# Layer 2's transposed h by way of DRAM and VectorE, its self product added in place, and the RMS factor spread with ones

## The diff under test

h of layer 2 is written to DRAM by pairs of row tiles (`h_store`), read back in the same 32 x 32 blocks as the adjacency, and transposed by VectorE's block transpose as four more units (16 to 19) of the adjacency's ring of two buffers; the relu is applied as it is split. The degree no longer multiplies h: the neighbour product alone is made (`w`), divided by the degree and given its bias in PSUM (`degmul`), and the self product is accumulated onto that (`ws`). The GpSimd step `hs` and the TensorE step `ht` are gone; the norms that overwrite y wait for the stores. The RMS factor is split into two parts, put on diagonals, and spread by two products with a 128 x 128 tile of ones instead of two with the identity. The order lists of all engines are new. `v_u` of layer 0 now lies over part of `adj_lo`.

```diff
+                    if n < 2 * NT:
+                        rows = adj_d[g, c * HALF:(c + 1) * HALF, m * P:(m + 1) * P]
+                    else:
+                        c, d = divmod(n - 2 * NT, ND)
+                        for pair in (2 * c, 2 * c + 1):
+                            sp.wait_ge(h_out[pair], 16 * (g + 1))
+                        rows = h_rows[c * HALF:(c + 1) * HALF, d * P:(d + 1) * P]
...
+                elif kind == "h_store":
+                    pair = step[1]
+                    if g > 0:
+                        sp.wait_ge(turn_ok, upto(g - 1, UNITS, UNITS))
+                    sp.wait_ge(y_ok, upto(g, 3 * NT, NT + 2 * pair + 2))
+                    sp.dma_start(h_rows[pair * CH:(pair + 1) * CH, :].rearrange("(t p) d -> p t d", p=P),
+                                 y[:, 2 * pair % TH:2 * pair % TH + 2, :]).then_inc(h_out[pair], 16)
...
-                elif kind == "hs":
...
-                    for t in (2 * pair, 2 * pair + 1):
-                        nc.gpsimd.tensor_scalar(hs[:, t % 2, :], y[:, t % TH, :], 0.0, deg[:, 1, t:t + 1],
-                                                ALU.max, ALU.mult).then_inc(hs_ok, 1)
...
-                    nc.scalar.activation(ht_hi[:, d, :], bank(RING[d]), ACT.Copy).then_inc(ht_hi_ok, 1)
+                    nc.scalar.activation(ht_hi[:, d, :], turned[:, n % 2, :], ACT.Relu).then_inc(ht_hi_ok, 1)
...
                     if L == 2 and half == 1:
-                        dve.wait_ge(hs_ok, upto(g, NT, t - TH + 1))
+                        dve.wait_ge(h_out[(t - TH) // 2], 16 * (g + 1))
                     if L == 3 and half == 0:
-                        dve.wait_ge(hs_ok, upto(g, NT, TH + t + 1))
+                        dve.wait_ge(h_out[(TH + t) // 2], 16 * (g + 1))
...
-                    nc.vector.tensor_tensor(ht_lo[:, d, :], bank(RING[d]), f(ht_hi[:, d, :]), ALU.subtract).then_inc(ring_free, 1)
+                    nc.vector.scalar_tensor_tensor(out=ht_lo[:, d, :], in0=turned[:, n % 2, :], scalar=0.0, in1=f(ht_hi[:, d, :]),
+                                                   op0=ALU.max, op1=ALU.subtract).then_inc(adj_ok, 1)
...
-                    for q in range(2):
-                        last = nc.vector.tensor_scalar(rms_rows[:, q, :], ident[:, :], 0.0, rms[:, q:q + 1], ALU.mult, ALU.add)
-                    last.then_inc(rms_rows_ok, 1)
+                    hi, lo = rms_split[:, 0:2], rms_split[:, 2:4]
+                    nc.vector.tensor_copy(hi, rms).then_inc(rms_hi_ok, 1)
+                    dve.wait_ge(rms_hi_ok, upto(g, NC, c + 1))
+                    nc.vector.tensor_tensor(lo, rms, f(hi), ALU.subtract).then_inc(rms_lo_ok, 1)
+                    dve.wait_ge(rms_lo_ok, upto(g, NC, c + 1))
+                    nc.vector.tensor_tensor(diag_of(g), ident[:, :].unsqueeze(1).broadcast_to([P, 4, P]),
+                                            f(rms_split[:, :]).unsqueeze(2).broadcast_to([P, 4, P]), ALU.mult).then_inc(rms_rows_ok, 1)
...
-                elif kind == "ht":
...
-                        for q in range(2):
-                            at = slice((2 * second + q) * P, (2 * second + q + 1) * P)
-                            last = nc.tensor.transpose(bank(RING[d])[:, at], hs[:, q, d * P:(d + 1) * P], ident[:, :])
-                    last.then_inc(ht_mm, 1)
...
-                                three(o, ht_hi[:, d, at], ht_lo[:, d, at], wb_hi[:, d, :], wb_lo[:, d, :], d == 0, False)
-                                last = three(o, pt_hi[:, d, at], pt_lo[:, d, at], wb_hi[:, ND + d, :], wb_lo[:, ND + d, :], False, d == ND - 1)
+                                last = three(o, pt_hi[:, d, at], pt_lo[:, d, at], wb_hi[:, ND + d, :], wb_lo[:, ND + d, :],
+                                             q == 0 and d == 0, False, skip=True)
...
+                elif kind == "ws":
...
+                    pe.wait_ge(scaled_p_ok, upto(g, TH, 2 * c + p + 1))
+                    for q in range(2):
+                        o = bank(RING[p])[:, q * D:(q + 1) * D]
+                        at = slice((2 * p + q) * P, (2 * p + q + 1) * P)
+                        for d in range(ND):
+                            last = three(o, ht_hi[:, d, at], ht_lo[:, d, at], wb_hi[:, d, :], wb_lo[:, d, :], False, d == ND - 1, skip=True)
+                    last.then_inc(ws_mm, 1)
...
-                    for q in range(2):
-
-                        last = nc.tensor.matmul(bank(hid_of(g, c)[1][1])[:, q * P:(q + 1) * P], rms_rows[:, q, :], ident[:, :], start=True, stop=True)
-                    last.then_inc(bcast_mm, 1)
+                    o = bank(hid_of(g, c)[1][1], CH)
+                    nc.tensor.matmul(o, ones_r[:, :], diag_of(g)[:, 0:2, :], start=True, stop=False)
+                    nc.tensor.matmul(o, ones_r[:, :], diag_of(g)[:, 2:4, :], start=False, stop=True).then_inc(bcast_mm, 1)
```

More of the change, by code:

```diff
@@ L64, in gnn_stack @@
         ident = sb("ident", [P, P])
-        ones = sb("ones", [P, 1])
+        ones, ones_r = sb("ones", [P, 1]), sb("ones_r", [P, P], f32r)
         bias1, bias2, bias3 = (sb(n, [P, D]) for n in ("bias1", "bias2", "bias3"))
@@ L69, in gnn_stack @@
         epsilon_col, eps_ident = sb("epsilon_col", [P, 1]), sb("eps_ident", [P, P])
-        adj_hi, adj_lo = sb("adj_hi", [P, NT, N], f32r), sb("adj_lo", [P, NT, N], f32r)
+        adj_hi = sb("adj_hi", [P, NT, N], f32r)
+        with ExitStack() as over:
+            sb("before_v_u", [P, NT * N - 2 * D], scope=over)
+            v_u = sb("v_u", [max(nodes * per_tile for nodes, per_tile, _ in SPACES), 2, D], scope=over)
+        adj_lo = sb("adj_lo", [P, NT, N], f32r)
         blocks = sb("blocks", [P, 4, HALF])
@@ L128, in gnn_stack @@
         hid = sb("hid", [P, NH, CH])
-        sq_sum, sq = sb("sq_sum", [P, CH]), sb("sq", [P, 2, CH])
+        sq_sum = sb("sq_sum", [P, CH])
+        with ExitStack() as over:
+            sq = sb("sq", [P, 2, CH], scope=over)
+        diag = sb("diag", [P, 4, P], f32r)
         act_hi, act_lo = sb("act_hi", [P, 2, 2, CH], f32r), sb("act_lo", [P, 2, 2, CH], f32r)
[L131 to L134, removed]
+        fixed = sb("fixed", [P, 2, P])
+        rms_cols = sb("rms_cols", [P, 4])
+        msq, rms = rms_cols[:, 0:2], rms_cols[:, 2:4]
+        rms_split = sb("rms_split", [P, 4], f32r)
         def f(view):
@@ L173, in gnn_stack @@
         y_ok, h_hi_ok, h_ok = sem("y_ok"), sem("h_hi_ok"), sem("h_ok")
-        hs_ok = sem("hs_ok")
+        scaled_p_ok, ws_mm, h_out = sem("scaled_p_ok"), sem("ws_mm"), [sem(f"h_out{p}") for p in range(NT // 2)]
         agg_mm = sem("agg_mm")
@@ L265, in gnn_stack @@
[L265 to L283, removed]
+                aggr.3.6@0 h_lo.3.2@0 turn.1@-1 rms_rows.3@1 fix_lo.4@0 norm.3.4@0 h_lo.3.3@0 norm.3.5@0 fix_lo.5@0
@@ new lines, in gnn_stack @@
+                scale.3.0@1 norm.3.6@0 norm.3.7@0 h_lo.3.4@0 h_lo.3.5@0 scale.3.1@1 scale.3.2@1 bn.1.0@-1 result.2@1
+                h_lo.3.6@0 scale.3.3@1 adj_lo.0@-1 h_lo.3.7@0 turn.2@-1 act_lo.3.0@1 adj_lo.1@-1 turn.3@-1 adj_lo.2@-1
+                ac_hi.0@0 adj_lo.3@-1 aggr.1.0@-1 ac_lo.0@0 turn.4@-1 bn.1.2@-1 adj_lo.4@-1 act_lo.3.1@1 fix_lo.6@0
+                aggr.1.2@-1 turn.5@-1 act_lo.3.2@1 turn.6@-1 fix_lo.7@0 adj_lo.5@-1 turn.7@-1 adj_lo.6@-1 norm.1.0@-1
+                act_lo.3.3@1 ac_hi.1@0 norm.1.1@-1 turn.8@-1 adj_lo.7@-1 ac_lo.1@0 turn.9@-1 norm.1.2@-1 result.3@1
@@ new lines, in gnn_stack @@
+                h_lo.1.0@-1 msq.0@0 rms_rows.0@0 adj_lo.8@-1 norm.1.3@-1 turn.10@-1 h_lo.1.1@-1 scale.0.0@0 adj_lo.9@-1
+                scale.0.1@0 scale.0.2@0 scale.0.3@0 turn.11@-1 adj_lo.10@-1 h_lo.1.2@-1 h_lo.1.3@-1 act_lo.0.0@0 bn.1.4@-1
+                bn.1.6@-1 act_lo.0.1@0 turn.12@-1 aggr.1.4@-1 aggr.1.6@-1 norm.1.4@-1 h_lo.1.4@-1 act_lo.0.2@0 adj_lo.11@-1
+                norm.1.5@-1 turn.13@-1 adj_lo.12@-1 norm.1.6@-1 h_lo.1.5@-1 h_lo.1.6@-1 norm.1.7@-1 adj_lo.13@-1 h_lo.1.7@-1
+                turn.14@-1 turn.15@-1 act_lo.0.3@0 adj_lo.14@-1 pt_lo.1.0.0@-1 msq.1@0 ac_hi.2@0 pt_lo.1.0.1@-1 rms_rows.1@0
@@ new lines, in gnn_stack @@
+                adj_lo.15@-1 wadd.1.0.0@-1 ac_lo.2@0 bn.2.0@-1 pt_lo.1.1.0@-1 wadd.1.0.1@-1 aggr.2.0@-1 scale.1.0@0
+                scale.1.1@0 scale.1.2@0 bn.2.2@-1 aggr.2.2@-1 result.0@0 norm.2.0@-1 scale.1.3@0 act_lo.1.0@0 norm.2.1@-1
+                pt_lo.1.1.1@-1 norm.2.2@-1 act_lo.1.1@0 norm.2.3@-1 h_lo.2.0@-1 wadd.1.1.0@-1 h_lo.2.1@-1 bn.2.4@-1
+                wadd.1.1.1@-1 act_lo.1.2@0 deg@-1 aggr.2.4@-1 h_lo.2.2@-1 h_lo.2.3@-1 turn.16@-1 bn.2.6@-1 aggr.2.6@-1
+                ac_hi.3@0 norm.2.4@-1 act_lo.1.3@0 msq.2@0 h_lo.2.4@-1 norm.2.5@-1 h_lo.2.5@-1 norm.2.6@-1 rms_rows.2@0
@@ new lines, in gnn_stack @@
+                norm.2.7@-1 scale.2.0@0 ht_lo.0.0@-1 ac_lo.3@0 scale.2.1@0 h_lo.2.6@-1 scale.2.2@0 h_lo.2.7@-1 turn.17@-1
+                turn.18@-1 pt_lo.2.0.0@-1 pt_lo.2.0.1@-1 act_lo.2.0@0 ht_lo.0.1@-1 result.1@0 degmul.0.0@-1 fix_lo.0@-1
```

(49 more changed lines are left out.)

414 lines of the change are left out of this document (194 added, 220 removed).

## What the kernel has to compute

```python
# layer 1
h = relu(layernorm(x)); x = x + adj @ (h @ W) + b
# layer 2
h = relu(layernorm(x))
neigh = (adj / (rowsum(adj) + 1e-8)) @ h
x = x + relu(concat([h, neigh]) @ W + b)          # W has 2*256 rows
# layer 3
h = relu(layernorm(x))
u = (epsilon * h + adj @ h) @ W1 + b1              # 1024 hidden features
u = silu(u * rsqrt(mean(u*u) + 1e-6) * w)
x = x + u @ W2 + b2
```

## The kernel as it stood

| what | value |
|---|---|
| time, median of 3 runs | 2307.09 us (2306.78 to 2307.28) |
| profiled execution: time, span | 2309.39 us, 2307.3 us |
| TensorE busy (matmuls) | 2236.8 us, 97%, 14084 of them |
| VectorE busy | 1708.2 us, 74% |
| ScalarE busy | 1358.1 us, 59% |
| GpSimd busy | 1055.6 us, 46% |
| share of TensorE in the chain that ended last | 87% |
| DMA engines, main queue | 177.90 MB, 34.2% of their time |
| granted TensorE clock, mean | 0.995 of full speed |

### Profiler output for the unedited kernel

How to read it: one execution, slowest core, us unless ns; L and a number is a source line. 1 busy time by engine, 2 the same in 40 slices (tenths; PEclk the granted TensorE clock), 3 DMA queues, 4 the chain that set the end, 5 groups by cost and what they waited for, 6 DMA issues and landing times.

```text
span 2307.3 us, 43017 instructions
## 1 busy us (share of the span) xinstructions
PE 2236.8 (97%) x14084; PEld 2001.9 (87%) x14084; DVE 1708.2 (74%) x3673; ACT 1358.1 (59%) x3122; POOL 1055.6 (46%) x1369
## 2 busy tenths in 40 slices
PE   6798999999999999999999999999999999999999
PEld 4587888989889898988989898898988989898898
DVE  5767677786867878687786868778686887868665
ACT  3436465565656556566665656656564665656456
POOL 2144454444445444444445445445444544454453
PEclk9899999999999999999999999999999999999999
DMA  7725143242423324242342424324252333424000
GB/s 169 180 71 100 47 95 83 71 92 59 98 61 79 83 71 93 58 99 67 74 92 61 92 60 97 78 68 91 58 100 61 84 82 73 92 59 95 24 15 19
DMA packets 622243, 181.76 MB, mean 79 GB/s; under 512 B 548607, under 2 KB 587495, under 8 KB 622023
## 3 DMA queue, kind: packets, MB, share of 16 engines
q1 hardware_dynamic: 620871, 177.90, 34.2%
q0 software_dynamic: 480, 1.07, 0.3%
q10 hardware_dynamic: 672, 0.05, 0.0%
HBM read 161.48 MB, written 17.43 MB: 78 GB/s over the span
## 4 chain that ended last, share of the span: by engine, by line
PE 87%; DVE 4%; issue 2%; DMA 2%; POOL 2%; SPq 1%; ACT 1%; ACTq 0%; DVEq 0%; POOLq 0%
PE ps L1103 28%; PE ps L1104 27%; PE ps L1105 27%; PE ps L1215 1%; DVE y L1004 1%; PE ps L1274 1%; PE ps L1266 1%; SPq L554 1%; POOL sq_sum L691 1%; DVE h_lo L1010 1%; PE ps L1171 1%; DVE blocks L957 1%; DMA v_b<-in_L_gnn_b 1%; DVE sq_sum L1074 0%; PE ps L1160 0%
## 5 line engine op out<-in xcount | busy, mean ns | idle before, releaser
L1103 PE MATMUL ps<-adj_hi,h_hi 128*128 128x512 f32 x1536 | 619.1, 403 | 32.3 <-DVE h_lo L1010 30.7
L1105 PE MATMUL ps<-adj_hi,h_lo 128*128 128x512 f32 x1536 | 607.1, 395 | 0.0
L1104 PE MATMUL ps<-adj_lo,h_hi 128*128 128x512 f32 x1536 | 607.0, 395 | 0.0
L691 POOL TENSOR_TENSOR sq_sum<-sq_sum,sq 128x256 f32<-128x256 f32 x384 | 323.6, 843 | 255.5 <-ACT sq L824 239.7
L1103 PEld LDWEIGHTS ps<-adj_hi,h_hi 128*128 128x128 f32 x1536 | 289.8, 189 | 85.7 <-DVE h_lo L1010 36.3
L1105 PEld LDWEIGHTS ps<-adj_hi,h_lo 128*128 128x128 f32 x1536 | 289.0, 188 | 70.4
L1104 PEld LDWEIGHTS ps<-adj_lo,h_hi 128*128 128x128 f32 x1536 | 289.8, 189 | 47.0
L824 ACT ACTIVATE sq<-ps,b_col 128x256 f32<-128x256 f32 x512 | 214.3, 471 | 154.6 <-PE ps L1105 57.3
L1103 PE MATMUL ps<-ac_hi,w_hi 128*128 128x256 f32 x1024 | 289.8, 283 | 4.8 <-DVE ac_lo L1063 4.2
L1103 PE MATMUL ps<-w_hi,act_hi 128*128 128x256 f32 x1024 | 291.3, 285 | 1.6 <-DVE tail L1094 1.6
L1105 PE MATMUL ps<-w_hi,act_lo 128*128 128x256 f32 x1024 | 288.9, 282 | 0.0
(11 more groups left out here) (135 smaller groups left out, 5137.5 us busy)
## 6 DMA issues: line engine op xcount, KB each, us to landing
plain<-in_adj SPq DMA_DIRECT2D x256, 256.0 KB, 2.7
blocks<-in_adj SPq DMA_DIRECT2D x1024, 64.0 KB, 2.3
out_x<-tail SPq DMA_DIRECT2D x64, 256.0 KB, 2.2
x_rows<-in_x SPq DMA_DIRECT2D x16, 512.0 KB, 3.9
x_rows<-in_x SPq DMA_DIRECT2D x16, 384.0 KB
v_w<-in_L_gnn_W SPq DMA_DIRECT2D x10, 512.0 KB, 5.8
stage<-in_L_gnn_W SPq DMA_DIRECT2D x2, 1024.0 KB, 6.2
x_rows<-in_x SPq DMA_DIRECT2D x16, 103.0 KB
```

Source lines behind the costliest of these rows:

```text
L691: nc.gpsimd.tensor_tensor(sq_sum[:, :], sq_sum[:, :], sq[:, q, :], ALU.add).then_inc(sum_ok, 1)
L1103: nc.tensor.matmul(o, w_hi, m_hi, start=start, stop=False, skip_group_check=skip)
L1104: nc.tensor.matmul(o, w_hi, m_lo, start=False, stop=False, skip_group_check=skip)
L1105: return nc.tensor.matmul(o, w_lo, m_hi, start=False, stop=stop, skip_group_check=skip)
```

## Timing with the edit

Slower: a run takes 1.5% more time than it did.

The changed kernel takes 2339.81 us (median of 4 runs, 2338.77 to 2347.70) against 2306.94 us (2306.74 to 2307.28) for the kernel before on the same chip: 32.9 us slower. The ratio is 1.0152, with a 95% interval of 1.0132 to 1.0171. The profiled execution was the slowest of the four, 2347.7 us with a span of 2345.9 us, so what its profile shows is some 8 us more than the median has. Its granted TensorE clock was 0.993 of full speed against 0.995 before; by my estimate 0.002 of 2346 us, some 5 us, is the most that this can explain.

What follows compares the result with a forecast made beforehand. TensorE was taken to bound the kernel, busy for 2236.8 of 2307.3 us. 2307 us less 41 us of removed TensorE work plus 2 us of waits gave 2268 us, range 2255 to 2288 us.

Steps and rivals of the forecast that it cites:

- The removed work: TensorE, whole run: dropping the transposes of h saves 28 us, the cheaper RMS spread 13 us, together 41 us.
- The added work: VectorE: 64 more block transposes add 45 us, RMS writes no change; busy time from 1708 to about 1755 us, 78%.
- 2 us more of waits in all: TensorE, whole run: allowance of 2 us for new waits, as the DRAM round and degree scaling can hide.
- The way to end slower: Layer turns: fuller VectorE and norms awaiting h's store add 3.4 us idle a graph, 55 us, giving 2321 us; slower 0.06.
- The spread with ones: TensorE, RMS factor: two split products of 256 columns take 0.24 us instead of 0.45 a chunk, saving 13 us.
- The claim that every microsecond off TensorE shortens the run: TensorE, whole kernel: with some 30 us idle in all sixteen graphs, removed matrix work shortens the run, new waits lengthen it.

## Review

### Why the prediction was wrong

The change made the kernel 33 us slower (2339.8 against 2306.9 us) where 39 us less had been forecast, and what turned the gain into a loss is the new order of the steps on the engines. The same steps in another order (the lists of before, with the new steps put in and some moved) took 2301.6 us, 38 us less than the changed kernel and 6.5 less than the kernel before. Sixteen moves a graph in VectorE's list alone took the changed kernel to 2318.4 us, five in GpSimd's list alone to 2329.4. The order matters because the program fixes it on each engine: in the pause followed through the trace, one late step held all that stood behind it, ready or not. The order doesn't explain all: TensorE's pauses grew by 78 us, of which the other order does away with 45, and some 33 stand in both orders.

- **The removed work: right.** It said that the transposes of h give TensorE 28 us back and the spread with ones 13, together 41. Between the first and the last main product (those of the splitting into three), the part that isn't pause fell from 2150.1 to 2107.8 us, by 42. A pause here is what a product starts later than the usual distance from the one before allows.
- **The added work: right.** VectorE was to go from 1708 to about 1755 us and went to 1751.5; a block transpose takes 0.70 us, the low part of the transposed h (`ht_lo`) 0.68, and the RMS factor takes 0.18 + 0.17 + 0.69 = 1.04 us of VectorE a chunk, against an estimate of 1.0. (1755 us of 2268 is 77%, not the 78% given.) The total is right for this order only: with the same steps in the other order VectorE was busy for 1784.5 us.
- **"2 us more of waits in all": this is the step that failed.** The pauses between TensorE's products grew from 58.5 to 136.9 us, by 78 us, which swallowed the 42 saved and left 36 (in the profiled execution, which took 8 us more than the median). The visible part is the idle time: 117.7 us against 70.5, or 4.3 us in each 150 us of the steady part against 0.9. The step was reckoned from what was added and whether it could hide; the order lists, all of them replaced by the diff, were taken as neutral. Nothing in the trace of before can price a new list, so this term had no row under it, and yet it got the smallest allowance of the sum and a range of some 20 us.
- **The way to end slower: too small, and mostly the wrong cause.** It named 3.4 us of idle more in each graph, 55 us in all, from a fuller VectorE and from norms that wait for the stores of h, and 2321 us. The recorded idle did grow by 47.2 / 16 = 3.0 us a graph, but what such a sum adds to the time are the pauses, and they grew by 78 / 16 = 4.9. With the stores and every wait for them taken out the kernel still took 2334.5 us, and with the added block transposes cut to 32 of 512 columns, 33 us off VectorE, 2335.7. These two explain some 6 and 5 us in this order. In the pause that was followed, a list was at work: `sumsq` waited for ScalarE's reading of its bank, ScalarE for a turned block of the adjacency that its list has ahead of that, and VectorE had two other steps ahead of the turn. The other order does away with 24 of the 26 us of waits at `sumsq`, with VectorE 33 us busier than in the changed kernel.
- **The spread with ones.** With the old spread put back the changed kernel took 2340.7 us, the same as with the new one within the noise of some 5 us. Its saving of 13 us is real work off TensorE and can't be seen in the time as long as TensorE waits.
- **The claim that every microsecond off TensorE shortens the run.** It holds for the kernel before, where TensorE was idle for 0.9 us in 150. It holds only as long as the other engines deliver on time. In the other order the kernel gains 6.5 us of the 41.

The Trainium skill, page "Trainium Architecture — The Big Picture", section "Inside one NeuronCore", says that each engine has its own instruction stream and that they synchronize only through semaphores. The trace agrees as far as it goes: from 1473 to 1478 us a block transpose that came late on VectorE was handed on through ScalarE to TensorE, which then lost 1.4 us (1478.21 - 1476.58 - 0.23).

What stays open. Which of the sixteen moves on VectorE count wasn't tried singly; nor was TensorE's, ScalarE's or SyncE's list alone. The values of VectorE's list (22 us) and GpSimd's (11 us) needn't add up, and the two weren't tried together. Nor is it settled what keeps the other order at 2301.6 us, 34 us above the 2268 predicted: by the starts of its products its pauses are 92.0 us against 58.5 before the change, and the wait for h_lo still comes 34 times in place of 18. A still better list may exist, or the new steps may need some of it. One lead stands in the rows: in the other order VectorE's three steps for the RMS factor took 1.74 us a chunk against 1.04, by their rows 107.9 us against 63.6, and no run puts the old spread into that order. The moves of the other order were chosen for the changed steps, and the kernel before was given none of its own, so the 6.5 us between the two are not a fair price of the steps. Which waits the moves on GpSimd shorten isn't shown either.

### What to carry to other kernels

Where a kernel fixes the order of the steps on every engine, a change that brings new lists is two changes. Price the steps from the rows, but give the lists a term of their own with a wide range (here two orders of the same steps lay 38 us apart, nearly the whole saving of 41), and measure the new steps in the old lists first. When work leaves the busiest engine and the time doesn't fall, compare that engine's idle in equal stretches of the steady part, then follow one wait back through the engines in the timeline: in the one followed here each step was cheap, and moves in the lists of engines that were busy for 75% and 38% of the time gave back 22 and 11 us.

### What the runs showed of the hardware that was not expected

**Recorded idle understates TensorE's pauses.** The idle grew by 47 us, while the starts of the products show 78 us more of pauses. Products of 512 columns are recorded as 0.39 to 0.40 us and start 0.23 us apart, so where two starts lay 0.28 us further apart than that, only 0.11 us showed between the records. Where the question is what TensorE loses, distances between starts are the better measure.

**VectorE and GpSimd stretch each other.** In the changed kernel an h_lo of 128x256 takes between 0.374 and 0.967 us, with a median of 0.416; a norm, with a single tensor as input, between 0.365 and 0.973, with a median of 0.412; an adj_lo of 128x512 between 0.641 and 1.236, with a median of 0.683. Laid over GpSimd's records, the 96 h_lo and the 177 norms over 0.5 us and the 43 adj_lo over 0.8 us all ran beside a GpSimd instruction; of the 288 shorter h_lo 19% did. GpSimd's additions stretch too. The views of two tiles in the changed kernel, durations in ns as min/median/max:

```profile
L1040 DVE SCALAR_TENSOR_TENSOR h_lo<-y,h_hi x384: 374/416/967, 97.0 to 2259.9; 128x256 fp32r<-128x256 f32 x192
...
L718 POOL TENSOR_TENSOR sq_sum<-sq_sum,sq x384: 722/742/1296, 188.7 to 2329.2; 128x256 f32<-128x256 f32 x192
```

Not every step is touched: a block transpose took 0.660 to 0.715 us, though half of the 320 ran beside a GpSimd instruction.

So the time of a VectorE step depends on which GpSimd step it meets, and that is set by the two lists. The mean of h_lo, 384 of them, went from 0.482 us before to 0.510 in the changed kernel and 0.497 in the other order; the mean norm from 0.522 to 0.554 and 0.521. The Trainium skill, page "SBUF — State Buffer", section "SBUF: two separate sides", says that the port pair that VectorE and GpSimd share is an exclusive lock, held for the whole instruction, for VectorE operations in a 2-port mode, or with two SBUF inputs where the GpSimd operation reads SBUF. The trace agrees for adj_lo and h_lo, which read two tensors from SBUF; norms have one as input and are stretched too, and whether they run in a 2-port mode no run here shows. No run here separates this from the lists' other effects: how much of the 11 us of GpSimd's list is fewer such meetings isn't shown.
